# Loading x first, spreading the attention weight's sum between x tiles, and splitting the attention stores in a fused norm, attention and quantised FFN kernel

### What is the reference?

```python
# x: (2, 1024, 512); w_attn, mask: (512, 512); w_gate, w_up: (1376, 512); w_down: (512, 1376)
xn = (x - mean(x)) / sqrt(var(x) + 1e-5)
block_mask = mask.reshape(16, 32, 16, 32).sum(axis=(1, 3)) > 0      # 32 x 32 blocks
attn = xn @ (w_attn * repeat(block_mask)).T

def qdq(x, 128):      # FP4 levels, a scale per tensor and one per 16 columns, last 128 columns kept
    s = max(max(abs(x)) / (448 * 6), 1e-12)
    sb = clip(max over 16 of abs(x / s) / 6, 1e-12, 448)
    return round_to_fp4(x / s / sb) * sb * s

xq, wg, wu = (qdq(a[:, up_reorder_index], 128) for a in (xn, w_gate, w_up))
h = silu(xq @ wg.T) * (xq @ wu.T)
out = qdq(h[:, down_reorder_index], 128) @ qdq(w_down[:, down_reorder_index], 128).T * out_scale
out = x + attn + out + xn @ lr_A @ lr_B
```

### Which lines change?

x's first half is issued before the mask and the attention weight. VectorE takes the statistics of that half first, then the mask. The mask's block sums become one entry of the ring of PSUM banks between x tiles 2 and 3, and the four quarters of the attention weight's sum are put behind the turns of x tiles 4 to 7. The overall maximum of that weight is reduced on GpSimd behind the first weight gather, and attention products 0 to 3 are shifted behind later x tiles. Weight group 4 gets a bounce buffer of its own, `store5`, and the second gather doesn't wait for that group's store any more. Two attention copies are put ahead of ScalarE's wait for the second gather. The attention stores signal two semaphores, one per half; the first pairs wait for the first half, pair 4 for the second.

```diff
--- before.py
+++ after.py
@@ -73,7 +73,7 @@
     TG = T // NG
 
     EARLY = 5
-    FIRST = [("w", j) for j in range(8)] + [("x", t) for t in range(NT)]
+    FIRST = [("w", j) for j in range(8)] + [("x", t) for t in range(3)] + [("mask", 0)] + [("x", t) for t in range(3, NT)]
     RING = (0, 5, 6, 7)
     assert NT == 16 and D == 512 and CT == [4, 4, 3] and len(GROUPS) == 3
 
@@ -163,6 +163,7 @@
         wd = RD[:, :].bitcast(F16).rearrange("p (f c s d) -> p f c s d", f=FT, c=KT, s=2)
 
         ident16 = sb("ident16", [P, P], F16)
+        store5 = sb("store5", [P, 3 * D], F32)
         ident = sb("ident", [P, P], F32)
         uix = sb("uix", [P, KT], I32)
         dix = sb("dix", [P, FT], I32)
@@ -223,7 +224,8 @@
         s_wdg = sem("w_down_gathered")
         s_xsc, s_wsc, s_dsc, s_hsc = (sem(f"{n}_scale_ready") for n in ("x", "gate_up", "down", "h"))
         w_rows = sem("w_rows")
-        a_mm, a_acc, a_st = sem("attn_product"), sem("attn_added"), sem("attn_stored")
+        a_mm, a_acc = sem("attn_product"), sem("attn_added")
+        a_st = [sem(f"attn_stored{h}") for h in range(2)]
         h_mm, h_silu, h_mul, h_red = (sem(n) for n in ("gate_up_product", "silu_ready", "h_ready", "h_block_max"))
         s_zero = sem("padding_zeroed")
         b_mm, b_out = sem("down_product"), sem("out_ready")
@@ -286,8 +288,8 @@
 
             j0, n, _ = WG[g]
             a = RH[:, (NT + WG[g - 1][0]) * D:(NT + WG[g - 1][0] + n) * D]
-            if g in (0, 2):
-                a = (bounce, RW[:, D * CJ[2]:D * CJ[2] + KT * TG])[g // 2]
+            if g in (0, 2, 4):
+                a = (bounce, RW[:, D * CJ[2]:D * CJ[2] + KT * TG], store5)[g // 2]
             return a[:, 0:n * D].rearrange("p (k n) -> p k n", k=KT)
         wd_stores = [len(range(p, FT, 4)) for p in range(4)]
         PIECES = [(g0 * P, nf * P, min(nf * P, QH - g0 * P)) for g0, nf in GROUPS]
@@ -314,6 +316,14 @@
                          allow_slow_non_contiguous=True).then_inc(s_ix, 16)
             sp.dma_start(lra, lr_a.rearrange("(k p) r -> p k r", p=P)).then_inc(s_lr, 16)
             sp.dma_start(lrb, lr_b).then_inc(s_lr, 16)
+            def load_x(n):
+                g = NT // len(s_xl)
+                sp.dma_start(x_raw[:, n * g:(n + 1) * g, :],
+                             x_rows[n * g * P:(n + 1) * g * P, :].rearrange("(t p) d -> p t d", p=P)
+                             ).then_inc(s_xl[n], 16)
+
+            for n in range(4):
+                load_x(n)
             sp.dma_start(mk.bitcast(I32).rearrange("p (c k) -> p c k", c=KT),
                          mask.rearrange("(c p) k -> p c k", p=P)).then_inc(s_mk, 16)
             sp.dma_start(aw, w_attn.rearrange("(c p) k -> p c k", p=P)).then_inc(s_aw, 16)
@@ -322,12 +332,6 @@
             sp.dma_start(osc[:, :], out_scale.rearrange("(c p) -> p c", p=P),
                          allow_slow_non_contiguous=True).then_inc(s_small, 16)
 
-            def load_x(n):
-                g = NT // len(s_xl)
-                sp.dma_start(x_raw[:, n * g:(n + 1) * g, :],
-                             x_rows[n * g * P:(n + 1) * g * P, :].rearrange("(t p) d -> p t d", p=P)
-                             ).then_inc(s_xl[n], 16)
-
             def store_x(g):
                 sp.wait_ge(n_lo, (g + 1) * NT // NG)
                 for k in range(KT):
@@ -340,8 +344,6 @@
                 at = (g % 2) * n * P
                 sp.dma_start(wt_dram[c][:, at:at + n * P].rearrange("(k p) n -> p k n", p=P),
                              w_bounce(g)).then_inc(s_wTs[g], 16)
-            for n in range(4):
-                load_x(n)
             store_w(0)
             load_x(4)
             load_x(5)
@@ -353,11 +355,11 @@
             for g in range(2, 6):
                 store_w(g)
 
-            def store_acc(t):
-                sp.wait_ge(a_acc, t + 1)
-                sp.dma_start(out_rows[bass.ds(t, 1)].rearrange("a p d -> p (a d)"), tile_of(x_raw, t)).then_inc(a_st, 16)
-            with sp.Fori(0, NT) as t:
-                store_acc(t)
+            for h in range(2):
+                with sp.Fori(h * NT // 2, (h + 1) * NT // 2) as t:
+                    sp.wait_ge(a_acc, t + 1)
+                    sp.dma_start(out_rows[bass.ds(t, 1)].rearrange("a p d -> p (a d)"),
+                                 tile_of(x_raw, t)).then_inc(a_st[h], 16)
             sp.dma_start(wd_raw, w_down.rearrange("(c p) f -> p c f", p=P)).then_inc(s_wdl, 16)
             for f in range(FT):
                 n = P if f < FT - 1 else FL
@@ -423,16 +425,14 @@
                     in_offset=bass.IndirectOffsetOnAxis(ap=dix[:, f:f + 1].bitcast(U32), axis=0)
                 ).then_inc(s_wl[group_of(j)], 16)
 
-            for j in range(CJ[2]):
-                load_w(j)
-            overall(1, aw1, gw1)
-            for j in range(CJ[2], NW):
+            for j in range(NW):
                 load_w(j)
             pool.wait_ge(s_small, 32)
             pool.wait_ge(s_wTs[0], 16)
             pool.wait_ge(s_wTs[1], 16)
             pool.wait_ge(s_wmax, 2)
             gather_w(0)
+            overall(1, aw1, gw1)
             overall(3, awg, gwg)
             overall(4, awu, gwu)
             overall(2, aos, gos)
@@ -440,9 +440,9 @@
             pool.wait_ge(s_wTs[2], 16)
             gather_x(0)
             pool.wait_ge(s_wTs[3], 16)
-            pool.wait_ge(s_wTs[4], 16)
             pool.wait_ge(s_wmax, 4)
             gather_w(1)
+            pool.wait_ge(s_wTs[4], 16)
             pool.wait_ge(s_wTs[5], 16)
             pool.wait_ge(s_wmax, 6)
             gather_w(2)
@@ -487,7 +487,8 @@
             for f in range(FT):
                 gather(RD[:, f * D:(f + 1) * D], wdt_dram, dix[:, f:f + 1], s_wdg)
             overall(5, awd, gwd)
-            pool.wait_ge(a_st, 16 * NT)
+            for h in range(2):
+                pool.wait_ge(a_st[h], 16 * NT // 2)
             for q in range(4):
                 rows = slice(q * T // 4, (q + 1) * T // 4)
                 g.dma_start(out.rearrange("a s d -> (a s) d")[rows, :], x_rows[rows, :],
@@ -549,8 +550,10 @@
                     n, j = FIRST[i - len(RING)]
                     if n == "w":
                         pe.wait_ge(s_wTc, j + 1)
+                    elif n == "x":
+                        pe.wait_ge(n_lo, j + 1)
                     else:
-                        pe.wait_ge(n_lo, j + 1)
+                        pe.wait_ge(s_mask, 2)
 
             def first_turn(i):
                 n, j = FIRST[i]
@@ -560,6 +563,10 @@
                     if j == g0:
                         pe.wait_ge(s_wl[group_of(j)], 16 * count)
                     turn4(ring(n, j), w_raw[:, j, :]).then_inc(s_wT, 1)
+                elif n == "mask":
+                    pe.wait_ge(s_mask, 1)
+                    nc.tensor.matmul(ring(n, j)[:, 0:msum.shape[2]], ones32, msum[:, 0, :], start=True,
+                                     stop=True).then_inc(s_mb, 1)
                 else:
                     pe.wait_ge(n_xs, j + 1)
                     turn4(ring(n, j), x_raw[:, j, :]).then_inc(n_xT, 1)
@@ -572,26 +579,23 @@
                               k == 0, k == KT - 1)
                 m.then_inc(a_mm, 1)
 
-            pe.wait_ge(s_mask, 1)
-            nc.tensor.matmul(ps[:, 1, 0:msum.shape[2]], ones32, msum[:, 0, :], start=True, stop=True).then_inc(s_mb, 1)
-            for i in range(4):
-                first_turn(i)
-            pe.wait_ge(s_wm, 1)
             for k in range(KT):
                 nc.tensor.matmul(ps[:, 1 + k, :], lrat[:, k * P:(k + 1) * P], lrb, start=True, stop=False)
-                for c in range(KT):
-                    m = nc.tensor.matmul(ps[:, 1 + k, c * P:(c + 1) * P], aw[:, c, k * P:(k + 1) * P], ident[:, :],
-                                         start=False, stop=(c == KT - 1))
-            m.then_inc(s_w1f, 1)
-            for i in range(4, 16):
+            for i in range(len(FIRST)):
                 first_turn(i)
-            pe.wait_ge(s_w1l, 1)
-            pe.wait_ge(n_lo, 2)
-            attn(0, 0)
-            for t in range(NT // 2, NT):
-                first_turn(8 + t)
-                if t % 2 and t < NT - 1:
-                    q = (t - NT // 2) // 2 + 1
+                n, t = FIRST[i]
+                if n == "x" and 4 <= t < 8:
+                    if t == 4:
+                        pe.wait_ge(s_wm, 1)
+                    k = t - 4
+                    for c in range(KT):
+                        m = nc.tensor.matmul(ps[:, 1 + k, c * P:(c + 1) * P], aw[:, c, k * P:(k + 1) * P], ident[:, :],
+                                             start=False, stop=(c == KT - 1))
+                    m.then_inc(s_w1f, 1)
+                if n == "x" and t > 8 and t % 2:
+                    q = (t - NT // 2) // 2
+                    if not q:
+                        pe.wait_ge(s_w1l, 1)
                     attn(q, q % 2)
 
             def w_first(j):
@@ -922,67 +926,67 @@
```

(95 more changed lines are left out.)

### What did one profiled run look like?

How to read it: one execution, slowest core, us unless ns; L and a number is a source line. 1 busy time by engine, 2 the same in 40 slices (tenths; PEclk the granted TensorE clock), 3 DMA queues, 4 the chain that set the end, 5 groups by cost and what they waited for, 6 DMA issues and landing times.

```text
span 565.5 us, 7518 instructions
## 1 busy us (share of the span) xinstructions
PE 481.6 (85%) x2574; PEld 264.7 (47%) x2574; DVE 401.2 (71%) x670; ACT 209.4 (37%) x361; POOL 135.5 (24%) x137
## 2 busy tenths in 40 slices
PE   1936889939799999999999897999936599999983
PEld 1632556614355555455554445666622244444431
DVE  1889688643578888657757767777569999999710
ACT  1172756621444444433332121323223444444310
POOL 6651002172222211200045000000001344444430
PEclk9966799978799999999999998999976799999998
DMA  8998133599301000002244940000002588888891
GB/s 242 386 395 296 43 107 129 179 372 412 157 14 34 23 0 1 0 11 102 76 119 107 206 84 1 0 1 1 2 0 52 102 129 138 135 136 133 139 126 27
DMA packets 74250, 65.25 MB, mean 115 GB/s; under 512 B 51472, under 2 KB 56592, under 8 KB 74224
## 3 DMA queue, kind: packets, MB, share of 16 engines
q1 hardware_dynamic: 64416, 37.90, 25.0%
q0 software_dynamic: 9808, 27.01, 19.3%
HBM read 32.19 MB, written 25.36 MB: 102 GB/s over the span
## 4 chain that ended last, share of the span: by engine, by line
PE 69%; DVE 13%; DMA 6%; issue 5%; ACT 4%; POOL 2%; POOLq 0%; SPq 0%; ACTq 0%
PE ps L528 20%; PE ps L529 20%; PE ps L530 20%; PE ps L519 7%; DMA RH<-gate_up_turned_dram,uix 2%; DVE amx L922 2%; DMA gate_up_turned_dram<-RH 1%; DMA out_dram<-RH 1%; DMA RH<-in_L_ffn_w_gate_dram,dix 1%; DVE RX L911 1%; PE ps L635 1%; DVE ps L1271 1%; PE ps L583 1%; PE ps L581 1%; DVE RW L885 1%
## 5 line engine op out<-in xcount | busy, mean ns | idle before, releaser
L528 PE MATMUL ps<-RW,RX 128*128 128x512 f16 (+1 forms) x448 | 165.0, 368 | 8.6 <-ACT RH L1391 8.6
L529 PE MATMUL ps<-RW,RX 128*128 128x512 f16 (+1 forms) x448 | 165.0, 368 | 0.0
L530 PE MATMUL ps<-RW,RX 128*128 128x512 f16 (+1 forms) x448 | 164.7, 368 | 0.0
L528 PE MATMUL ps<-RD,RX 128*128 128x512 f16 x176 | 68.6, 390 | 22.8 <-DMA RX<-RX 20.4
L1060 DVE SCALAR_TENSOR_TENSOR RH<-ps,sc,RH 128x512 f32 (+2 forms) x48 | 32.6, 679 | 51.3 <-ACT RH L1485 51.3
L529 PE MATMUL ps<-RD,RX 128*128 128x512 f16 x176 | 68.5, 389 | 0.0
L530 PE MATMUL ps<-RD,RX 128*128 128x512 f16 x176 | 68.2, 388 | 0.0
L528 PEld LDWEIGHTS ps<-RW,RX 128*128 128x128 f16 (+1 forms) x448 | 44.7, 100 | 50.0 <-ACT RH L1391 8.7
L530 PEld LDWEIGHTS ps<-RW,RX 128*128 128x128 f16 (+1 forms) x448 | 44.6, 100 | 46.7 <-issue 3.9
L529 PEld LDWEIGHTS ps<-RW,RX 128*128 128x128 f16 (+1 forms) x448 | 44.6, 99 | 41.7 <-issue 3.0
L1485 ACT ACTIVATE RH<-ps,sc 128x512 f32<-128x512 f32 (+2 forms) x48 | 30.7, 640 | 87.5 <-PE ps L530 87.5
(11 more groups left out here) (145 smaller groups left out, 679.6 us busy)
## 6 DMA issues: line engine op xcount, KB each, us to landing
RH<-in_L_attn_data_dram SPq DMA_DIRECT2D x8, 512.0 KB, 12.3
x_turned_dram<-RX SPq DMA_DIRECT2D x16, 256.0 KB, 2.8
out_dram<-RH SPq DMA_DIRECT2D x16, 256.0 KB, 12.3
out_dram<-in_L_attn_data_dram POOLq DMA_DIRECT2D x4, 1024.0 KB, 15.3
out_dram<-RX POOLq DMA_DIRECT2D x16, 256.0 KB, 4.0
gate_up_turned_dram<-RH SPq DMA_DIRECT2D x3, 1024.0 KB, 7.8
RD<-in_L_ffn_w_down_dram SPq DMA_DIRECT2D x1, 2752.0 KB, 13.2
w_down_turned_dram<-RH SPq DMA_DIRECT2D x10, 256.0 KB, 2.2
```

The source lines that it names most:

```text
L528: nc.tensor.matmul(dst, lh, rh, start=first, stop=False)
L529: nc.tensor.matmul(dst, lh, rl, start=False, stop=False)
L530: return nc.tensor.matmul(dst, ll, rh, start=False, stop=last)
```

### What were the times without the change?

| | |
|---|---|
| time, median of 3 runs | 564.24 us (564.14 to 565.36) |
| time of the profiled execution | 567.72 us |
| its span | 565.5 us |
| TensorE matmuls busy | 481.6 us (85%) |
| VectorE busy | 401.2 us (71%) |
| ScalarE busy | 209.4 us (37%) |
| GpSimd busy | 135.5 us (24%) |
| DMA moved | 65.25 MB |
| granted clock, mean | 0.933 |

### What happened to the run time?

Run time went up by 1.4%.

| | before | after |
|---|---|---|
| median | 565.22 us (10 runs, 563.9 to 573.9) | 574.23 us (10 runs, 569.1 to 577.8) |
| ratio, 95% interval | 1 | 1.0143 (1.0107 to 1.018) |
| profiled execution | 567.72 us, span 565.5 us | 568.52 us, span 566.7 us |
| granted clock, mean | 0.933 | 0.936 |
| matmuls busy | 481.6 us | 477.4 us |

The change made the kernel 1.4% slower, where 544 us and a gain had been forecast. The two profiled executions lie closer together than the medians: the one before took 2.5 us more than its median, the one after 5.7 us less. So the traces are read for the order of events and the waits in each, and what a change is worth in all is taken from the timed medians.

A forecast was written before the change was run, and what follows sets the result against it. VectorE was taken to bound the stretch up to the weight loop, a row of transfers from there to the first gate/up pair. Gains 6 + 5 + 7 + 4 = 22, less 2, gave 20 us: 544 us, between 536 and 553.

The forecast's parts named there:

- Prologue: Before the weight loop: x first and statistics ahead of the mask partly use VectorE's early idle time; 6 us gain.
- the way to the other side: Reduction behind the first gather stalls VectorE ten microseconds and more, loop some 15 us late, 567 us; slower 0.04.
- The second gather: Behind the loop: with its own bounce, the second weight chunk's gather no longer waits for a second store; 5 us.
- ScalarE's copies and the store wait: Behind the loop: attention copies run before the gather, 7 us gone; final attention store's wait, 4 of 7 us saved.
- The step that cost the gain: After ScalarE's waits: TensorE, at full occupancy, simply starts earlier; no separate size given.

The follow-up runs named there:

- the part behind the loop alone: Kernel before plus group 4's bounce buffer, second gather ahead of its store, attention copies ahead of ScalarE's wait, stores in halves; old prologue order: 570.12 us, ratio 1.0028.

### Why was the prediction wrong?

Two steps of the prediction failed: that the new order of the prologue starts the weight loop 6 us earlier, and that the pairs of x tiles start as soon as ScalarE is ready for them.

**The main cause.** GpSimd changes to another kind of instruction, first to a reduction and then to a multiplication, and each time nothing is recorded on it for 6 to 9 us behind its configuration instruction. In the kernel before, both stretches lay in time in which the kernel waited anyway. The change put the first one in front of VectorE and laid the second one open in front of TensorE. With the two moved into idle time by one tiny instruction each, and nothing else altered, the changed kernel took 556.9 us in place of 574.2 and was 1.8% faster than before (0.9819, 0.975 to 0.9888). Singly they were worth 9.0 us (multiplication) and 8.0 us (reduction) by the medians. The kernel before, timed beside each of them, gives ratios of 1.0143 with neither moved, 0.9945 and 1.0012 with one and 0.9819 with both, so about 11, 7 and 18 us. The lowest times, 568.5, 558.9, 562.5 and 551.6 us, give 9.6, 6.0 and 16.9 us.

That it is a cost of the first instruction of a kind and no wait for the gathers was tested. With a tiny instruction of the kind run once earlier, the multiplication started at 142.20 us, as soon as the last gather had been issued, and the reduction at 47.05, right behind its gathers. That the cost is a loading of code is what the Trainium skill says ("GPSIMD Engine Reference", section 2.1, Instruction dispatch): the first call of freshly loaded code costs about 6 us behind `MODIFY_POOL_CONFIG`, with no instruction in the profile to show it. The traces here agree for the last change of kind, from multiplications back to a reduction near 300 us, which took 6.1 to 6.7 us in all eight traces; this is the line of the kernel before:

```profile
307.67 0.38 POOL L403 PARTITION_ALL_REDUCE sc<-sc  x1 [6.14 <-issue]
```

Elsewhere it took longer: 6.9 to 7.6 us where a tiny instruction had paid it early, and 8.2 to 8.9 us where it lay open behind gathers. The share of the transfer engines that were busy doesn't explain that by itself. It was 0.21 to 0.24 near 300 us and 0.99 to 1.02 in the open loads of the multiplication, but 0.76 to 0.90 in those of the reduction at 8.3 to 8.6 us, and 1.04 in the 6.26 us that this reduction's load took in the kernel before. What sets the length is not settled.

**Prologue, forecast 6 us of gain: measured 5.6 us of loss.** The forecast was that the early idle time of VectorE would be used. It was, by 2.1 us in the first 20 us, and given back twice. First, VectorE waited 4.86 us for ScalarE, whose square root for the statistics of x's first half stands in its program behind the copies of the first eight weight tiles:

```profile
25.22 0.20 DVE L904 RECIPROCAL rs<-rs 128x8 f32<-128x8 f32 x1 [4.86 <-ACT rs L1370]
```

It was busy for 4.94 of the 10 us from 20 us on, in place of 9.66 in the kernel before. Second, the attention maximum is now reduced behind the first weight gather, whose last issue ends at 45.6 us. In the kernel before, the code load for this reduction ran from 25.9 to 32.1 us, between two groups of weight loads, and VectorE waited 0.64 us for its result. In the changed kernel it ran from 45.70 to 53.92 and VectorE waited 5.29 us. The weight loop started at 78.69 us in place of 73.06. The prediction had named this stall as the way to the other side, with ten microseconds and more of it, a loop some 15 us late and 567 us in all, and gave it 4%. It was half as long as that, and no term of the sum stood for it: the "6.26 <-issue" before that reduction in the trace of before is a price that moves with the reduction, and it grew to 8.31 us. With that load hidden the loop started at 73.03 us, and with both hidden at 75.40, so the new order of the prologue gained nothing even then; the wait for ScalarE was 5.43 and 4.86 us in those two traces. Whether an earlier square root would give a gain was not tested. Two pairs of runs agree by their times: with the loads hidden the kernel with the new prologue took 556.9 us and the one with the old prologue 557.4; with the loads left where they were they took 574.2 and 570.1.

**The second gather, forecast 5 us: right, at 6.9.** It was issued 31.0 us behind the start of the loop (109.69 less 78.69) in place of 37.9 us (110.92 less 73.06). What was not counted: the store that it no longer waits for now runs beside it, took 9.00 us, and the gathers behind wait for it and for the next. Those twelve started 45.5 us behind the loop's start in place of 43.1.

**ScalarE's copies and the store wait, forecast 7 and 4 us: right in sum for ScalarE.** It was ready for the pairs 11.2 us earlier (131.24 against 142.40), although the loop started 5.6 us later. That is 16.8 us within the stretch, where 5 + 7 + 4 = 16 had been forecast. The total is closer than its terms, by luck: the gather gave 6.9 us, the copies 4.3 (the last one began 50.1 us behind the start of the loop in place of 61.3, of which the gather is 6.9) and the wait for the final store 5.6.

**The step that cost the gain** was the next one: that TensorE simply starts the pairs earlier once ScalarE is ready. They also need GpSimd, which works in the order of its program: twelve gathers, one issue each 1.25 us and more, to 139.76 us, then 8.62 us of code load, then the multiplication at 148.52. In the kernel before, GpSimd had issued its last gather by 131.06 and loaded the code while everything waited for the final store; its multiplication at 145.20 came as soon as VectorE had written the operand. So the 11.2 us of ScalarE were worth minus 3.3 us at the place that counts, and TensorE stood for 12.20 us. With the old prologue, the part behind the loop alone took 570.1 us (1.0028, 0.9981 to 1.0075), and 557.4 us with the multiplication's load moved ahead (0.9824, 0.9777 to 0.9872).

**The size.** Even with both loads hidden the gain is about 10 us and not 20. The first multiplication then comes at 136.5 us in place of 145.2. VectorE had written its operand by 131.2 us, and directly in front of the multiplication stand the gathers' issues on GpSimd, 135.49 us the last. They are the limit that remains in that trace.

**What stays open.** In the first pair of traces the span grew by only 1.2 us, while the medians differ by 9.0. The traced execution of the changed kernel had the lowest time of its twelve. A second trace of it had a span of 571.4 us, with the loop 1.5 us later, 0.7 us more behind it and 1.5 us more at a granted clock of 0.50 after TensorE's stall; about 1 us of its 4.7 came later and was not traced to a cause. Why these differ from one execution to the next is not settled. That moving both loads pays doesn't hang on it, since medians and lowest times agree on it; how many microseconds of the loss each load stands for does, as the three ways of counting above show.

### What carries over to other kernels?

When an engine's instruction shows idle time "until issue" behind a configuration instruction, note it as a price that goes wherever the instruction goes, and ask where it lies after the change. A first use of another kind of GpSimd instruction can be paid in idle time by one tiny instruction of that kind; here two of them turned 1.4% of loss into 1.8% of gain. And when a wait is removed, list every engine that the next stage needs, with the time at which each is free: the wait may have been hiding another that is nearly as long.

### What did the runs show of the hardware?

- The indirect gathers bring no new load on GpSimd: between the pairs' multiplications single gathers are issued (154.90 us in the changed kernel), and no further configuration instruction stands behind them. Going from reductions to multiplications and back brings one, each time.
- TensorE's matmuls can take twice as long while the profile gives a granted clock of 1.00; whether the record misses a lower clock there isn't shown. In the trace of the kernel with only the part behind the loop, groups of eight small matmuls of the attention weight took 2.07 us until 34 us; in the kernel before the same took 1.16 us from 19.7 us on. The prologue is the same in both up to there. TensorE had been idle before 15 us in both. TensorE's turns of x's tiles then went on at 42.59 us in place of 35.39, and the weight loop started at 79.49 us in place of 73.06; in the run with the same prologue and the tiny multiplication it was 73.73. The two timelines of TensorE, first the slow one:

```profile
15.02 3.67 PE L522 MATMUL ps<-ident,RH 128*128 128x128 f32 x16 [2.09 <-DMA RH<-in_L_ffn_w_gate_dram,dix]
...
20.73 2.07 PE L586 MATMUL ps<-ident,RW 128*128 128x128 f32 x8
...
32.75 2.08 PE L586 MATMUL ps<-ident,RW 128*128 128x128 f32 x8
```

```profile
15.06 3.67 PE L519 MATMUL ps<-ident,RH 128*128 128x128 f32 x16 [2.59 <-DMA RH<-in_L_ffn_w_gate_dram,dix]
...
19.72 1.16 PE L583 MATMUL ps<-ident,RW 128*128 128x128 f32 x8
```

- A stall of TensorE costs more than its length: in the second trace of the changed kernel it stood from 138.7 to 151.6 us, the granted clock fell from 0.98 to 0.50 by the window from 144 us and stayed there from 152 to 156 us, in which the engine worked without a pause.
